# Post-norm attention and mixture of experts on one core: slot scatters and slot-table fetch ahead of the shared tiles' accumulating stores, gathers four tiles ahead

### What is the reference?

```python
x = _layernorm(x + attn(x))            # windowed attention, 8 heads, window 128
# feed-forward part
scores = softmax(xf @ gate_w.T)
weights, idx = top_k(scores, 2)
eo = expert_e(xf)                      # silu(x w1) * (x w3), then w2; E = 8, 512 -> 256 -> 512
y = sum of the two chosen experts' outputs, weighted
z = silu(xf @ ws1.T) * (xf @ ws3.T) @ ws2.T     # shared expert
x = _layernorm(x + y + z)
```

### What was edited?

The fetch of the slot table is issued right after the last record scatters; the first two accumulating stores, which stood between and behind these scatters, come after it. The transposes of the table happen one tile step earlier (`SLOT_Q` 8 for 9). All gathers are issued four steps ahead, from step 8 on, where the first two were issued together at step 9. A shared tile's store is issued one step after its tile, for two steps before, and from the fifth on it waits for the store four before it. The first result scatter moves from step 13 to step 14.

```diff
-        SLOT_Q = S1 - 3
+        SLOT_Q = S1 - 4
...
                 pool.wait_ge(*taken(k, k0))
+                if k0 >= 4:
+                    pool.wait_ge(*stored(k - 4, k0 - 4))
                 pool.dma_start(eo_d[k * P:(k + 1) * P, :], result(k0), accum_op=ALU.add).then_inc(eo_out[k0 % 4], 16)
...
             table_constants()
-            z_store(0, 0)
             scatter_records(NG - 1, range(G))
-            z_store(1, 1)
...
+            slot_table()
+            z_store(0, 0)
+            z_store(1, 1)
...
             def step(q, q0):
-                if kind(q0 + 4) == "ex" and q0 + 4 > S1 + 1:
+                if kind(q0 + 4) == "ex":
                     gather(q + 4, q0 + 4)
-                if q0 >= 4 and q0 - 2 < S1:
-                    z_store(q0 - 2, q0 - 2)
-                if q0 + 3 == S1:
-                    for i in x2_out:
-                        pool.wait_ge(i, 32 * NT // 2)
-                    gather(q + 3, q0 + 3)
-                    gather(q + 4, q0 + 4)
-                if q0 == 6:
-                    slot_table()
-                if kind(q0 - 1) == "ex":
+                if q0 - 1 < S1:
+                    z_store(q0 - 1, q0 - 1)
+                if q0 == S1 + 2:
+                    scatter_results(q - 2, q0 - 2)
+                if kind(q0 - 1) == "ex" and q0 > S1 + 1:
                     scatter_results(q - 1, q0 - 1)
...
-                if kind(q0 + 4) == "ex" and q0 + 4 > S1 + 1:
-                    gather_index(q + 4, q0 + 4)
-                if q0 + 3 == S1:
+                if q0 + 4 == S1:
                     dve.wait_ge(idx_s, 1)
-                    gather_index(q + 3, q0 + 3)
+                if kind(q0 + 4) == "ex":
                     gather_index(q + 4, q0 + 4)
```

### Where does the old version spend its time?

One profiled execution on the slowest core, in us unless ns is written; L12 is line 12 of the kernel. 1 busy time (PEld: TensorE's weight loads), 2 busy tenths in 40 slices (PEclk: granted clock), 3 DMA queues, 4 the chain that ended last, 5 costly groups with the idle time before them and its releaser, 6 DMA issues.

```text
span 1601.2 us, 31929 instructions
## 1 busy us (share of the span) xinstructions
PE 1564.6 (98%) x9650; PEld 1384.2 (86%) x9651; DVE 938.9 (59%) x2563; ACT 720.6 (45%) x1626; POOL 680.9 (43%) x637
## 2 busy tenths in 40 slices
PE   7899999999999999999999999999899999999997
PEld 6899999989999999989999999987678888888886
DVE  5555555655556555665566555668545555555376
ACT  4434333443334433443334333446455555555454
POOL 3323333243333533334324433253355555555376
PEclk9999999999999999999999999999999999999999
DMA  8122111110111111111112111139688888999995
GB/s 289 57 60 64 36 34 34 44 54 33 33 33 59 39 33 33 43 55 33 33 33 60 38 33 33 40 118 242 144 203 224 214 217 218 215 217 216 276 364 198
DMA packets 100960, 176.27 MB, mean 110 GB/s; under 512 B 11742, under 2 KB 28638, under 8 KB 100336
## 3 DMA queue, kind: packets, MB, share of 16 engines
q1 hardware_dynamic: 79360, 134.76, 25.3%
q0 software_dynamic: 20064, 40.86, 14.1%
q10 hardware_dynamic: 1488, 0.04, 0.1%
HBM read 128.04 MB, written 57.02 MB: 116 GB/s over the span
## 4 chain that ended last, share of the span: by engine, by line
PE 88%; DMA 5%; POOL 2%; DVE 2%; issue 2%; SPq 1%; ACT 1%; POOLq 0%; DVEq 0%; ACTq 0%
PE bank L1251 32%; PE bank L1174 14%; PE bank L1349 12%; PE bank L1326 7%; PE bank L1202 6%; PE bank L1300 6%; PE bank L1284 3%; PE bank L1313 3%; PE bank L1150 2%; DMA w_raw<-in_w2T 1%; PE bank L1185 1%; DMA passing<-in_wqkvT 1%; DMA slot_d<-rec_last,slot_last 1%; DMA slot_t<-slot_d,blk_u 1%; DMA bx<-x_d,idxc 1%
## 5 line engine op out<-in xcount | busy, mean ns | idle before, releaser
L1251 PE MATMUL bank<-wh,xh 128*128 128x512 f32 (+2 forms) x896 | 338.3, 378 | 2.4 <-DVE wl L1465 2.4
L1251 PE MATMUL bank<-wl,xh 128*128 128x512 f32 (+2 forms) x896 | 327.6, 366 | 0.0
L1251 PE MATMUL bank<-wh,xl 128*128 128x512 f32 (+2 forms) x896 | 327.1, 365 | 0.0
L737 POOL TENSOR_TENSOR rnorm<-ssmax,nhalf 128x4 f32<-128x4 f32 x128 | 131.8, 1030 | 389.3 <-DVE ssmax L1503 384.0
L1251 PEld LDWEIGHTS bank<-wh,xh 128*128 128x128 f32 x896 | 170.0, 190 | 29.1 <-DVE wl L1465 1.6
L1251 PEld LDWEIGHTS bank<-wh,xl 128*128 128x128 f32 x896 | 169.8, 189 | 28.5
L1251 PEld LDWEIGHTS bank<-wl,xh 128*128 128x128 f32 x896 | 170.0, 190 | 22.6
L923 ACT ACTIVATE sq<-bank 128x512 f32<-128x512 f32 x128 | 75.9, 593 | 169.2 <-PE bank L1251 166.2
L1511 DVE TENSOR_TENSOR qkn<-bank,rnorm 128x512 f32<-128x512 f32 x128 | 88.4, 690 | 107.6 <-POOL rnorm L737 107.6
L1498 DVE TENSOR_REDUCE ssum<-sq 128x4 f32<-128x512 f32 x128 | 87.7, 685 | 104.5 <-ACT sq L923 95.5
L1349 PE MATMUL bank<-woh,oh 128*128 128x256 f32 (+1 forms) x512 | 147.6, 288 | 1.0 <-DVE xr L1573 1.0
(11 more groups left out here) (225 smaller groups left out, 3866.6 us busy)
## 6 DMA issues: line engine op xcount, KB each, us to landing
w_raw<-in_w2T SPq DMA_DIRECT2D x71, 512.0 KB
eo_d<-zero_d SPq DMA_DIRECT2D x36, 256.0 KB, 3.0
xt<-in_xT SPq DMA_DIRECT2D x33, 256.0 KB, 3.1
xr<-in_x SPq DMA_DIRECT2D x32, 256.0 KB, 2.7
x_d<-xr SPq DMA_DIRECT2D x32, 256.0 KB, 2.1
eo_d<-xr SPq DMA_DIRECT2D x32, 256.0 KB, 2.3
w_f<-in_w13T SPq DMA_DIRECT2D x8, 1024.0 KB, 11.4
ga<-eo_d SPq DMA_DIRECT2D x16, 512.0 KB, 5.5
```

The source lines that it names most:

```text
L737: pool.tensor_tensor(rnorm[:, :], ssmax[:, :], nhalf[:, :], ALU.pow).then_inc(rn_s, 1)
L1251: mm = pe.matmul(b[:, 0:n], a[:, par, c, :], wt[:, c, cols], start=(c == 0 and k == 0), stop=(c == DC - 1 and k == 2))
```

### What were the times without the change?

| what | value |
|---|---|
| device time, median of 3 runs | 1600.77 us |
| lowest, highest | 1597.9, 1603.06 us |
| span of the profiled execution | 1601.2 us |
| TensorE busy | 1564.6 us (98%) |
| VectorE, ScalarE, GpSimd busy | 938.9, 720.6, 680.9 us |
| chain that ended last | TensorE 88%, DMA 5%, GpSimd 2%, VectorE 2% |
| hardware queue q1 | 134.76 MB, 25.3% of 16 engines' span |
| software queue q0 | 40.86 MB, 14.1% of 16 engines' span |

### What was predicted before the run?

TensorE, nearly always busy elsewhere, was taken to wait on a serial chain of transfers at the change from shared to expert tiles. At most 13.8 us could come off; less 5 kept, about 9 us, giving 1592 us, range 1585 to 1601.

### Faster or slower?

Change in run time: -0.16%.

| | kernel before | changed kernel |
|---|---|---|
| device time, median of 20 runs each | 1598.38 us | 1596.24 us |
| lowest, highest | 1596.19, 1603.06 us | 1592.54, 1598.32 us |
| ratio, 95% interval | | 0.9984, 0.9978 to 0.9991 |
| span of the profiled execution | 1601.2 us | 1590.7 us |

By the ratio the kernel is faster by 0.16%; the medians are 2.1 us apart, where 9 us were forecast. The two profiled executions are 10.5 us apart, because they are extremes: the trace of before is of the slowest of its 20 runs (1603.06 us), that of after of the fastest of its 20 (1592.54 us). So the traces must be read for mechanisms, and each size be checked on further runs.

A forecast was written before the change was run, and what follows sets the result against it.

The forecast's parts named there:

- Where the time is lost: At the change from shared to expert tiles, 9.8 us lost behind the table and 4.0 us at a late gather.
- The late gather goes, with 1 to 2 us kept: Gather queued behind the first result scatter goes ahead of it; its 4.0 us go, except 1 to 2 us.
- The table lands at about 1121 us, with little or no stall: Slot table: scatters 10 us from 1105, fetch 5; landed about 1121, when TensorE wants it at about 1121.5.
- The weight loads stay, so the scatters won't be quick: Last scatters into the slot table: weight loads hold 77.5% of transfer time there and stay; scatters estimated at 10 us.
- 3 us of stall at the first gathers, behind the stores that pile up: After the table's fetch, stores wait for the fourth before, first gathers stand behind them; 3 us of stall kept.
- the 5 us kept elsewhere: Taken off the 13.8 us at the handover: 3 us at the first gathers, 1 to 2 at the late gather.
- Slower, if the scatters stay at 16 us and the table comes at about 1131 us: At the handover, weight loads keep scatters slow; stores and gathers ten us later, some 1606 us; slower given 0.09.
- within 0.3%: Whole kernel's time stays within 0.3% of before; chance 0.21.
- faster by more: Whole kernel faster by over 0.3%; chance 0.70.

### Why was the prediction right in direction and too large in size?

**Main cause.** The slot table landed 4 to 9 us earlier, but TensorE wanted it a whole tile, 4.75 us, earlier as well. So TensorE still stood on it for 3.1, 5.9 and 3.9 us in three traces of the changed kernel, against 6.5 and 6.0 us in two of the kernel before. With everything of the change kept but this deadline (the table transposed and the first two gathers issued at tile step 9 again, where the change has step 8) the kernel took 1594.21 us, a ratio of 0.9959 to the kernel before, where the whole change on the same chip took 1596.77 us, 0.9979. The earlier deadline gave back 2.6 us, about 40% of the 6 us that the rest of the change wins. Of that rest, the new order of scatters, fetch and stores alone gave 0.9983 and the later first result scatter alone 0.9983; the shared tiles' stores, issued a step earlier, were not taken alone.

**Where the time is lost: right.** The forecast put it at the handover from shared to routed tiles, 9.8 us behind the table and 4.0 us at a late gather. A second trace of the kernel before lost 10.2 and 3.0 us there.

**The late gather goes, with 1 to 2 us kept: right, and all of it went.** No trace of the changed kernel has a wait for a gather. With the first result scatter put behind its gather, and nothing else changed, the kernel took 0.9983 (0.9974 to 0.9992) of the time before: 2.7 us.

**The table lands at about 1121 us, with little or no stall: this step failed.** The forecast allowed 10 us for the scatters from 1105 us, and 5 for the fetch. In a run of the changed kernel near its median (1596.8 us) the last scatter was issued at 1106.9 and took 10.8, the fetch 7.6, and the table landed at 1126.2, about 5 us later than forecast. The fetch was the term furthest off, by 2.6 us: it took 7.1 to 9.5 us in all ten traces, and 9.15 in the trace that the forecast read. The issue was 1.9 us later than assumed, and the scatters' landing 0.8 us longer. (In the fastest run the issue was at 1105.5, but there TensorE wanted the table 1.3 us earlier too.) Taking the store from between the eight scatters hardly moved their end: from the first issue to the last they took 11.4 us, 11.6 before. With the later weight loads held until the table had landed, the transfer engines were 1% busy while the scatters were under way, and still these took 7.8 us and the fetch 7.4: the table came at 1122.9 us, after TensorE wanted it, with a wait of 0.7 us. So at step 8 it was late even without those loads beside the scatters; at step 9, with the loads running, it was 1.0 us late.

**The weight loads stay, so the scatters won't be quick: right.** Taking 0.39 MB of stores out of 1105 to 1116 us let 0.40 MB more of weights in (0.1 to 0.4 MB over three traces): the hardware queue went from 78.0% to 99.3%. The scatters went from 15.0 to 16.5 us to 10.8 to 13.4. Without the competing loads, 8.5 us sufficed even with a store ahead of them. But those loads are needed: held back, they made ScalarE wait 8.6 us for weights, and the kernel took 1.0006 of the time before. The Trainium skill, page "DMA: Bandwidth & Descriptors", section "Queues, rings and completion order", states that an engine takes turns between its queues, packet by packet; the 78.0% that became 99.3% when the other queue emptied fit that, but do not show the turns themselves.

**3 us of stall at the first gathers, behind the stores that pile up: did not come.** No trace of the changed kernel has a wait for a gather, so the 3 us kept there and the 1 to 2 us kept for the late gather were not used. The stall stood at the table instead, and it has a tail. After waits of 3.1, 3.9 and 5.9 us the next twelve matmuls took 4.34, 4.58 and 4.84 us instead of 2.75, at a mean granted clock of 0.83, 0.79 and 0.79 in the stretches around them (1.00 is the upper of its two levels, 2.4 GHz, 0.50 the lower, 1.2 GHz). With the table at step 9 the waits were 1.0 and 2.3 us, and the granted clock stayed at 1.00. The length of the wait alone does not decide it: with the new order alone, a wait of 1.9 us at the late gather was followed by twelve matmuls in 4.44 us, at a granted clock of 0.88 from 1170 to 1184 us. In all, the table cost 5.8, 7.5 and 9.8 us in three traces of the changed kernel, where 9.8 and 10.2 were lost before. That the 5 us kept elsewhere covered a part of this is luck.

**Slower, if the scatters stay at 16 us and the table comes at about 1131 us: did not happen.** The scatters fell to 10.8 and 12.2 us in two traces of the changed kernel, and the table came at 1124.0 to 1128.1 us.

**The sum.** The forecast of 1592 us was 1600.77 − 9. The kernel before has a median of 1598.38 us over 20 runs, so 2.4 us of the start were not there, and the win was 2.1 us (3.5 in the second comparison, 1600.26 to 1596.77). That lies inside the range, 1585 to 1601, but so would no change at all have done; and it lies within 0.3%, where faster by more was called likelier. By the traces of two runs near their medians, 13.2 us of loss became 7.5, 5.7 us less, and their spans differ by 4.3 us (1599.3 and 1595.0). In a slower run of the changed kernel (1599.86 us) 9.8 us were lost, only 3.4 less. What the other 1.4 us are, and why the first comparison gave less than the second, was not settled.

### What carries over to other kernels?

When a serial chain of transfers is started earlier, keep its consumer where it was until the landing is measured: here moving the consumer up by one tile took back 2.6 of some 6 us. Size each link of the chain by its own row (the fetch's 7.1 to 9.5 us, where 5 were assumed), and ask what will fill the room in the transfer engines that the change frees. A single trace may be of the slowest or the fastest run: repeat it before a few microseconds are forecast from it.

### What did the runs show of the hardware that was not expected?

A scatter of 128 records of 8 bytes, the last of eight, took 7.8 us from its issue to its landing with the transfer engines 1% busy. The fetch of 71 rows of 1 KB took 7.4 us right after, with four stores issued beside it and the engines 60% busy; no trace shows it on idle engines. The Trainium skill, page "DMA: Bandwidth & Descriptors", section "Anatomy of one DMA — SWDGE (gpsimd) path", gives a fit of about 2.0 us plus the bytes at 436 GB/s for one transfer. An estimate by that page is 2.0 us for such a scatter and 2.2 us for the fetch; the measured times are more than three times that, and they decide here.

Each of the first accumulating stores, of 256 KB, took 16 to 19 us to land beside the weight loads (in the kernel before) and 7 to 9 us when it was issued behind the table's fetch. With the loads held back in the kernel before it took 8 to 11 us, so most of the difference is the loads.
